# Four graph layers on 1024 nodes: nodes interleaved by pairs, the layer-0 block summed last, layer 3's weights applied behind its sum

## The diff under test

Seven things at once. (1) In pairs of blocks 0 to 2, block 2q+i holds the nodes 256c+2p+i, c the pair's place in `PAIR_ROW`; pair 3 keeps plain blocks. PSUM columns stay in node order, and copies out of PSUM take them with a stride of two. (2) The pairs are reordered, so that the layer-0 nodes lie in block 6 (`HEAD`), which is summed last; four tiles are split instead of three. (3) Layer 0's weights are loaded over ACT's queue; its small products are put between halves of the first tiles, and its second bias rides in a 26th row. (4) More multiplications of zeros, at other places. (5) Layer 1's bias rows are made by ACT and GpSimd, and aggH and aggL by pairs. (6) Layer 2's gamma and beta are folded into its weights on PE. (7) Layer 3's weights are applied behind the sum, in place of the turn back; its bias comes in through the residual, added on GpSimd. Shortened to its core:

```diff
-ORDER = [*range(1, NB), 0]
-EARLY, LATE = range(1, HB), range(HB, NB)
-SPLIT = [3, 4, 5]
+PAIR_ROW = [HALF, HALF + PAIR, PAIR, 0]
+LAST = NQ - 1
+HEAD = NB - 2
+EARLY, LATE = [4, 5], [0, 1, 2, 3, 7]
+ORDER = [*EARLY, *LATE, HEAD]
+SPLIT = [0, 1, 2, 3]
+        def in_blocks(ap, q):
+            if q == LAST:
+                return ap.rearrange("p (i n) -> p i n", i=2)
+            return ap.rearrange("p (n i) -> p i n", i=2)
...
-            sp_.dma_start(w0[:, 0:G0 * E0], t_in["w10"]).then_inc(w10_in, 16)
-            sp_.dma_start(w0[:, G0 * E0:], t_in["w20"]).then_inc(w20_in, 16)
+            act.dma_start(w0[:, 0:G0 * E0], t_in["w10"]).then_inc(w10_in, 16)
+            act.dma_start(w0[:, G0 * E0:], t_in["w20"]).then_inc(w20_in, 16)
...
-            keep_busy(turn, 7)
-            spread_eps()
+            keep_busy(turn, 6)
             layer0_degrees()
             keep_busy(turn, 8)
-            layer0_biases()
             layer0_gather()
-            a1_tile(1)
-            layer0_hidden()
-            pe.wait_ge(eps_ready, 1)
-            for k in EARLY:
-                eps_tile(k)
-            layer0_support()
-            a1_tile(2)
-            for k in LATE:
+            layer0_bias()
+            keep_busy(turn, 2)
+            spread_eps()
+            a1_tile(4, 0)
+            layer0_hidden(0)
+            layer0_hidden(1)
+            a1_tile(4, 1)
+            for g in range(2, G0):
+                layer0_hidden(g)
+            a1_tile(5, 0)
+            layer0_support()
+            a1_tile(5, 1)
+            pe.wait_ge(eps_ready, 1)
+            for k in (*EARLY, *LATE):
                 eps_tile(k)
             layer0_spread()
-            for j in SPLIT:
-                a1_split(j)
-            a1_tile(6)
-            a1_tile(7)
-            eps_tile(0)
-            a1_tile(0)
-            keep_busy(turn, 4)
+            a1_split(0)
+            a1_split(1)
+            a1_tile(7, 0)
+            a1_tile(7, 1)
+            a1_split(2)
+            a1_split(3)
+            eps_tile(HEAD)
+            a1_tile(HEAD, 0)
+            a1_tile(HEAD, 1)
+            keep_busy(turn, 3)
             hidden(0)
             hidden(1)
...
-                if s == 1:
+                if s == 2:
+                    turn_gamma_beta()
                     row_sums()
+                    idle_bank()        # waits for agg_lo 2, keep_busy(acc1[0], 3)
+                if s == 3:
+                    fold_weights()
...
-            turn3(0)
+            pe.wait_ge(xnT_copied, 3)
+            keep_busy(acc1[0], 2)
             neighbour_part(2)
-            transform3(0)
             neighbour_part(3)
-            turn3(1)
-            transform3(1)
-            turn3(2)
-            transform3(2)
-            turn3(3)
-            transform3(3)
...
-                    last = nc.tensor.transpose(blk(out_bank[q], i), blk(oT, 2 * q + i), ident[:, :])
+                    last = mm(blk(out_bank[q], i), blk(oT, 2 * q + i), w3, start=True, stop=True)
...
-            for g in range(2):
-                act.wait_ge(a1_mm, g + 1)
-                a(half(aggH, g), acc1[g][:, :], ACT.Copy).then_inc(agg_hi, 1)
+            for q in range(NQ):
+                if q % 2 == 0:
+                    act.wait_ge(a1_mm, q // 2 + 1)
+                else:
+                    act.wait_ge(agg_lo, q)
+                a(blocks(aggH, q), in_blocks(bank_pair(acc1, q), q), ACT.Copy).then_inc(agg_hi, 1)
...
-            v.tensor_scalar(b1lo[:, :], b1hi[:, :].bitcast(F32), b1sign[:, :], None, ALU.mult).then_inc(w_ready, 1)
-            v.scalar_tensor_tensor(b1R[0:2, :], b1in[:, :], ident[0:2, 1:2], b1lo[:, :], ALU.mult, ALU.add).then_inc(w_ready, 1)
+            a(b1R[0:1, :], b1in[0:1, :], ACT.Copy).then_inc(b1_done, 1)
+            gp.tensor_tensor(b1R[LOROW:LOROW + 1, :], b1in[LOROW:, :], b1hi[LOROW:, :].bitcast(F32), ALU.subtract).then_inc(b1_done, 1)
+            for i in (1, 2, 3):
+                add_tile(i)            # ahead of aggL on DVE
...
-                v.scalar_tensor_tensor(blk(xg, k), blk(r2, k), mv2b[:, k, 0:1], gam, ALU.subtract, ALU.mult).then_inc(xg_done, 1)
-                v.scalar_tensor_tensor(blk(xn, k), blk(xg, k), rs2[:, k:k + 1], bet, ALU.mult, ALU.add).then_inc(xn_done, 1)
+                v.tensor_scalar(blk(xn, k)[:, 0:D - 1], blk(r2, k)[:, 0:D - 1], mv2b[:, k, 0:1], rs2[:, k:k + 1],
+                                ALU.subtract, ALU.mult).then_inc(xn_done, 1)
...
+                a(blk(v3H, k), blk(r3, k), ACT.Copy, scale=rd3[:, k:k + 1])       # in v3_high
+                gp.tensor_tensor(blk(resid, k), b3bc, sq[:, k:k + 1].broadcast_to([P, D]), ALU.mult).then_inc(biased_done, 1)
+                gp.tensor_tensor(two(resid, q), two(resid, q), two(x2, q), ALU.add).then_inc(resid_done, 1)
+                v.tensor_tensor(two(o, q), two(o, q), two(x2, q), ALU.max).then_inc(x3_done, 1)   # in output
```

More of the change, by code:

```diff
@@ L91, in build @@
                                  weights[:, HID + 2 * D:])
-        wsum = sb("wsum", [P, D])
-        rows = sb("rows", [P, HID + 4 * D])
+        fold, wn, ws = sb("fold", [P, P]), sb("wn", [P, PQ]), sb("ws", [P, D])
+        gb_row, gb, sq = sb("gb_row", [1, 2 * D]), sb("gb", [P, 2]), sb("sq", [P, NB])
+        gamma, beta = gb[:, 0:1], gb[:, 1:2]
+        rows = sb("rows", [P, HID + 2 * D])
         wrms = rows[:, 0:HID]
-        b2bc, gam, bet, b3bc = (rows[:, HID + k * D:HID + (k + 1) * D] for k in range(4))
+        b2bc, b3bc = (rows[:, HID + k * D:HID + (k + 1) * D] for k in range(2))
         ident, epsI, eps, eps1 = sb("ident", [P, P]), sb("epsI", [P, P]), sb("eps", [P, 1]), sb("eps1", [1, 1])
-        b1in, b1hi, b1lo = sb("b1in", [2, HID]), sb("b1hi", [2, HID], F32R), sb("b1lo", [2, HID])
-        b1R, onesR, b1sign = sb("b1R", [P, HID], F32R), sb("onesR", [P, P], F32R), sb("b1sign", [2, 1])
+        b1in, b1hi = sb("b1in", [LOROW + 1, HID]), sb("b1hi", [LOROW + 1, HID], F32R)
+        b1R, onesR = sb("b1R", [P, HID], F32R), sb("onesR", [P, P], F32R)
         still = sb("still", [P, HALF], F32R)
@@ L122, in build @@
         a0 = sb("a0", [N0, N0])
-        ma, mas, maf, dd = (sb(s, [N0, G0, N0]) for s in ("ma", "mas", "maf", "dd"))
+        ma, mas, dd = (sb(s, [N0, G0, N0]) for s in ("ma", "mas", "dd"))
+        maf = sb("maf", [ROWS0, G0, N0])
         st0, mv0 = sb("st0", [N0, 6]), sb("mv0", [N0, 2])
@@ L173, in half, with columns, bank_pair, nodes_of @@
         def half(ap, g):
-            return ap[:, g * HALF:(g + 1) * HALF]
+            return ap[:, PAIR_ROW[2 * g] // HALF * HALF:][:, 0:HALF]
+        def columns(ap, q):
+            return ap[:, PAIR_ROW[q]:PAIR_ROW[q] + PAIR]
+        def bank_pair(banks, q):
+            at = PAIR_ROW[q] % HALF
+            return banks[q // 2][:, at:at + PAIR]
+        def in_blocks(ap, q):
+            if q == LAST:
+                return ap.rearrange("p (i n) -> p i n", i=2)
+            return ap.rearrange("p (n i) -> p i n", i=2)
+        def nodes_of(ap, k):
+            return in_blocks(ap, k // 2)[:, k % 2, :]
+        def half_blocks(ap):
+            return ap[:, SPLIT[0] * D:(SPLIT[-1] + 1) * D]
+        def blocks(ap, q):
+            return two(ap, q).rearrange("p (i n) -> p i n", i=2)
         def by_block(ap):
@@ L183, in along @@
             return ap.unsqueeze(2).broadcast_to([ap.shape[0], ap.shape[1], n])
+        at_b2 = sum(FIELDS[s] for s in ("x", "adj", "eye", "pairs", "member", "fusion"))
+        at_sel = at_b2 + FIELDS["b2"]
+        at_b1 = at_sel + FIELDS["select"]
         block = ctx.enter_context(nc.Block())
@@ new lines, in tile, with node_pair, nodes @@
+                sp_.dma_start(raw[:, j, :], lines).then_inc(adj_in[j], 16)
+            def node_pair(q, sem):
+                sp_.dma_start(two(x, q), rows_of(t_in["x"], q).rearrange("(p i) d -> p (i d)", i=2)).then_inc(sem, 16)
+            def nodes(k, sem):
+                sp_.dma_start(blk(x, k), rows_of(t_in["x"], LAST)[k % 2 * P:(k % 2 + 1) * P, :]).then_inc(sem, 16)
+            sp_.dma_start(in0[:, :], t_in["in0"]).then_inc(in0_in, 16)
+            node_pair(2, x_in)
+            tile(4)
@@ L206, in _ @@
+            node_pair(0, x_late_in)
+            node_pair(1, x_late_in)
+            nodes(7, x_late_in)
+            tile(5)
+            sp_.dma_start(s20[N0:N0 + 1, :, :].rearrange("m g d -> m (g d)"), t_in["in0"][0:1, at_b2:at_b2 + G0 * D]).then_inc(b2_in, 16)
+            nodes(HEAD, x_first_in)
+            for j in (0, 1, 2, 3, 7):
                 tile(j)
             sp_.dma_start(w1[:, :], t_in["L1_gnn_W1"]).then_inc(w1_in, 16)
-            sp_.dma_start(b1in[:, :], t_in["L1_gnn_b1"].partition_broadcast(2)).then_inc(w1_in, 16)
@@ L209, in _ @@
-            sp_.dma_start(rows[:, :], t_in["rows"].partition_broadcast(P)).then_inc(w_in, 16)
+            for row in (0, LOROW):
+                sp_.dma_start(b1in[row:row + 1, :], t_in["L1_gnn_b1"].partition_broadcast(1)).then_inc(w1_in, 16)
+            tile(HEAD)
```

(171 more changed lines are left out.)

271 lines of the change are left out of this document (130 added, 141 removed).

## The program it belongs to

```python
h = relu(layernorm(x)); x = x + L0(h, adj)   # only the first 25 nodes: 5 groups, two small graph convolutions
h = relu(layernorm(x)); x = x + L1(h, adj)
h = relu(layernorm(x)); x = x + L2(h, adj)
h = relu(layernorm(x)); x = x + L3(h, adj)

L1: agg = eps * x + adj @ x;  h = silu(rmsnorm(agg @ W1 + b1) * w);  h @ W2 + b2
L2: xn = layernorm(x) * gamma + beta;  s_out, s_in = rsqrt(column sums), rsqrt(row sums) of adj
    softplus(xn @ W_self + (xn - s_out * adj @ (s_in * xn)) @ W_neigh)
L3: relu(s_in * adj @ (s_in * (x @ W.T + b)))      # s_in: rsqrt of the row sums
```

## Baseline

| | before |
|---|---|
| time, median of 3 runs | 106.4 us (105.53 to 106.63) |
| time of the profiled execution | 106.74 us |
| its span, slowest core (core 6) | 104.6 us |
| spans of the 8 cores | 100.3 to 104.6 us |
| mean granted clock of the cores | 0.947 to 0.983 |
| PE busy | 92.6 us (89%) |
| DVE busy | 75.1 us (72%) |
| ACT busy | 52.5 us (50%) |
| POOL busy | 28.2 us (27%) |

### One profiled run, no edit

The page is one execution under the profiler, slowest core; times in us unless marked ns, Lnnn a source line. Parts: engine busy times, 40 slices in busy tenths (PEclk is TensorE's granted clock), DMA queues, the critical chain, the costliest instruction groups (busy, mean ns, idle before and its releaser), DMA issues.

```text
span 104.6 us, 1554 instructions; the slowest of 8 cores (100.3 to 104.6 us)
## 1 busy us (share of the span) xinstructions
PE 92.6 (89%) x479; PEld 71.2 (68%) x479; DVE 75.1 (72%) x252; ACT 52.5 (50%) x122; POOL 28.2 (27%) x43
## 2 busy tenths in 40 slices
PE   4999999999999977969488799999979789999950
PEld 3684579885785435659366688888848569998930
DVE  5372470808697899996999999999846989643170
ACT  3254009996000942661644778647436988631330
POOL 0052030000005000896834434422620340610000
PEclk9999955559999999999999999999999999999999
DMA  2989999998300000000000000000000000000033
GB/s 73 257 250 314 334 295 325 355 313 228 138 1 0 0 0 0 0 0 0 3 0 6 0 0 0 3 0 0 0 0 6 0 0 0 0 0 6 0 100 101
DMA packets 4237, 8.13 MB, mean 78 GB/s; under 512 B 356, under 2 KB 2532, under 8 KB 4230
## 3 DMA queue, kind: packets, MB, share of 16 engines
q1 hardware_dynamic: 4084, 7.97, 25.1%
q10 hardware_dynamic: 146, 0.07, 0.3%
HBM read 7.51 MB, written 0.52 MB: 77 GB/s over the span
## 4 chain that ended last, share of the span: by engine, by line
PE 57%; DVE 25%; issue 8%; ACT 6%; POOL 2%; DVEq 0%
PE turn L223 7%; PE acc L230 5%; PE acc L227 5%; PE acc L228 5%; PE mlp L342 5%; PE acc L237 4%; PE hid L285 4%; DVE rowsum L709 3%; PE turn L295 3%; DVE adjL L698 3%; DVE xn L882 2%; PE acc L252 2%; DVE u L899 2%; POOL rs L1057 2%; PE acc L323 2%
## 5 line engine op out<-in xcount | busy, mean ns | idle before, releaser
L227 PE MATMUL acc<-adjH,v2H 128*128 128x512 f32 (+1 forms) x46 | 17.7, 385 | 0.6 <-ACT v2H L536 0.5
L230 PE MATMUL acc<-adjH,v2L 128*128 128x512 f32 (+1 forms) x46 | 16.4, 356 | 0.4 <-DVE v2L L886 0.4
L228 PE MATMUL acc<-adjL,v2H 128*128 128x512 f32 (+1 forms) x46 | 16.3, 354 | 0.0
L1057 POOL TENSOR_TENSOR rs<-ve,power 128x2 f32<-128x2 f32 (+3 forms) x7 | 6.5, 929 | 34.0 <-DVE ve L723 22.7
L530 ACT ACTIVATE h<-x,sh,rs 128x128 f32<-128x128 f32 x8 | 3.4, 484 | 16.5 <-DVE sh L730 16.5
L223 PE MATMUL turn<-still 128*128 128x512 f32 x25 | 10.1, 563 | 1.5 <-DVE still L738 1.5
L342 PE MATMUL mlp<-weights,sT 128*128 128x128 f32 x64 | 8.8, 281 | 1.9 <-DVE x L921 1.9
L342 PEld LDWEIGHTS mlp<-weights,sT 128*128 128x128 f32 x64 | 7.8, 191 | 3.9 <-issue 1.8
L227 PEld LDWEIGHTS acc<-adjH,v2H 128*128 128x128 f32 x46 | 8.7, 189 | 2.3 <-ACT v2H L536 1.2
L230 PEld LDWEIGHTS acc<-adjH,v2L 128*128 128x128 f32 x46 | 8.7, 188 | 2.1 <-DVE v2L L886 0.8
L237 PE MATMUL acc<-raw,h 128*128 128x512 f32 x20 | 10.0, 633 | 0.0
(11 more groups left out here) (189 smaller groups left out, 198.0 us busy)
## 6 DMA issues: line engine op xcount, KB each, us to landing
raw<-in_adjT SPq DMA_DIRECT2D x8, 512.0 KB, 12.6
w<-in_w SPq DMA_DIRECT2D x2, 640.0 KB, 8.6
rows<-in_rows SPq DMA_DIRECT2D x1, 512.0 KB, 14.2
out<-w SPq DMA_DIRECT2D x4, 128.0 KB, 2.1
weights<-in_weights SPq DMA_DIRECT2D x1, 448.0 KB, 16.6
x<-in_x SPq DMA_DIRECT2D x1, 256.0 KB, 9.2
w<-in_L_gnn_W SPq DMA_DIRECT2D x1, 256.0 KB
x<-in_x SPq DMA_DIRECT2D x1, 192.0 KB, 4.0
```

Source lines behind the costliest of these rows:

```text
L227: mm(dst, sH, mH, start=start, stop=False)
L228: mm(dst, sH, mL, start=False, stop=False)
L230: return mm(dst, sL, mH, start=False, stop=stop)
L1057: return gp.tensor_tensor(dst, src, power[0:dst.shape[0], 0:n], ALU.pow)
```

## Measured

Run time went up by 15.1%.

| | before | after |
|---|---|---|
| time, median of 5 runs | 106.4 us | 122.3 us (121.04 to 122.83) |
| ratio, 95% interval | | 1.151 (1.145 to 1.157) |
| time of the profiled execution | 106.74 us | 122.31 us |
| its span, slowest core | 104.6 us (core 6) | 120.5 us (core 3) |
| spans of the 8 cores | 100.3 to 104.6 us | 111.6 to 120.5 us |

Predicted were 98.8 us, 95.6 to 103.0. PE and POOL are busy some 4 us longer, DVE and ACT as long as before, and the kernel takes 16 us more: most of what grew is waiting.

A forecast was written before the change was run, and what follows sets the result against it. The prediction took the kernel as bound by PE almost from end to end (busy 89% of the span), its early part running slowly. It summed 106.4 - 2.6 - 2.0 - 1.5 - 2.0 + 0.5 = 98.8 us, range 95.6 to 103.0.

The forecast's parts named there:

- Layer 0's products interleaved with wide sums keep the clock up, -2.6 us: PE from 16 to 24 us, clock 0.54: interleaving and two more multiplications by zeros keep the clock up mostly; -2.6 of 3.7 us.
- The bias rows off DVE let PE start earlier, -2.0 us: Layer 1's first product: bias rows made on ACT and GpSimd, sum split by quarters, so PE starts earlier; -2.0 us.
- DVE paces the loop; one operation less and later row sums give -1.5 us: From 40 to 60 us, DVE busy 18.91 of 20: dropping each block's gamma product and moving row sums later gives -1.5 us.
- Layer 3 without its transposes, -2.0 us: Layer 3, between the two large sums: eight products behind the sum replace transposes, and copies and DVE steps go; -2.0 us.
- Five more multiplications of zeros, +0.5 us: Five added multiplications by zeros on PE, mostly placed in waits, were to cost +0.5 us.
- The strongest way to the other side: Clock falls as before or longer, strided copies and second queue delay first sums 3 us, GpSimd residual delays outputs 4: 108 us.
- The chance of 0.04 for slower: Whole kernel: probability 0.04 of slower by over 1%, against 0.91 for faster by over 1% and 0.05 for within 1%.

## Review

### Why the prediction was wrong

The main cause of the outcome is the order of work in the loop over layer 1's blocks: changing that order, and leaving out the three multiplications of zeros in it, took 12.8 of the 15.9 us away. Its largest single part is one DVE operation of 0.34 us. It makes the low part of v2 (v2 is a block's input to layer 2's sum, split into a high and a low part), and the change put it behind the weighting of a later block (the product with the rmsnorm's weights). That weighting needs a product that PE makes in the same step and ACT squares. PE, which asks for the low part in that step, then waits for the whole round. With that one operation put back the changed kernel took 116.2 us, not 122.3; with it alone moved in the kernel before, that took 113.9 us, not 106.4. With the loop's row sums, splittings and zeros also put back the changed kernel took 112.0 us, with the second scale and the folded weights made earlier as well 109.5, and with layer 0's weights back on one queue besides 108.5. The last is ahead of the loop. All of it sums to 13.8 of the 15.9 us.

Point by point:

- *Layer 0's products interleaved with wide sums keep the clock up, -2.6 us.* Wrong on six of the eight cores. Before, the slowest core had a granted clock of 0.54 from 16 to 24 us and 1.00 from there; after, 0.50 in that stretch and 0.64 from 24 to 28. The products took 3.9 and 3.5 us, against 4.1 and 3.5. The low level (half of full, 1.2 of 2.4 GHz) had begun ahead of them in both (0.64 from 12 to 16 us before, with PE busy throughout, and 0.65 after, with PE waiting 1.8 us for the first tile in that stretch), and the work put between them ran at it too. Only cores 5 and 7 show what was meant: there the products took 2.4 and 1.9 us. Half of a tile's sum, on core 3 and on core 5:

```profile
13.83 2.08 PE L289 MATMUL acc<-raw,h 128*128 128x512 f32 x2 [1.83 <-DMA raw<-in_adjT]
```

```profile
11.50 1.12 PE L289 MATMUL acc<-raw,h 128*128 128x512 f32 x2 [0.59 <-DMA raw<-in_adjT]
```

  Those two cores have their first x1 at 45.0 and 45.8 us, the others at 49.9 to 52.0. But the time is that of the slowest core. That wide sums keep the clock up had not been read from any row.
- *The bias rows off DVE let PE start earlier, -2.0 us.* The mechanism was there and worth more than forecast, but nothing of it was left at the loop. The wait for the rows went, and from the end of layer 1's sum to the first x1 it is 9.7 us (42.3 to 52.0) against 13.7 (37.6 to 51.3). But that sum ended 4.7 us later: it started 2.0 us later, had more of its work at the low clock, and waited 1.3 us for DVE's low part of the fourth tile that the change splits, a wait that the kernel before does not have and seven of the eight cores show. Net +0.7 us.

```profile
38.69 0.50 PE L280 MATMUL acc<-adjH,v2H 128*128 128x512 f32 x1 [1.26 <-DVE adjL L756]
```

- *DVE paces the loop; one operation less and later row sums give -1.5 us.* This is the step that failed. The loop took 15.8 us more. I counted DVE's busy time, 18.91 of 20 us, and took what the change removed from it. I did not follow the order: that the low part of v2 had moved to the end of the step, that the weighting ahead of it waits for a product of PE's same step, and that row sums a step later meet no splittings to cover them. DVE sat idle 6.1 us in the step of the row sums on the slowest core (3.6 to 6.1 us on the eight), and its own busy time over the kernel hardly moved (75.1 and 74.8 us).
- *Layer 3 without its transposes, -2.0 us.* Nothing came of it: from the end of layer 2's last sum to the end of the last vector operation it is 19.3 us before (82.9 to 102.2) and 19.3 after (99.0 to 118.3). Layer 3's sum did start 1.7 us sooner behind layer 2 (2.1 us against 3.8), which is about the gain that was forecast. It then took 14.9 us instead of 13.6, 1.3 us of them a wait of PE for the values of the third pair of blocks, and the work behind it took 0.5 us longer. As I read it, with the transposes gone nothing covered the softplus and layernorm of that pair, and they got no faster. A part of that may lie with GpSimd. The first two of DVE's low parts take 0.61 us together, the next two, beside GpSimd's new residual products, 1.23 us:

```profile
101.06 0.61 DVE L1052 SCALAR_TENSOR_TENSOR v2L<-r,rd,v2H 128x128 fp32r<-128x128 f32 x2 [0.74 <-ACT v2H L641]
...
102.57 1.23 DVE L1052 SCALAR_TENSOR_TENSOR v2L<-r,rd,v2H 128x128 fp32r<-128x128 f32 x2
```

```profile
101.42 0.87 POOL L1158 TENSOR_TENSOR xnT<-rows,sq 128x128 f32<-128x128 f32 x2
102.37 0.88 POOL L1160 TENSOR_TENSOR xnT<-xnT,x 128x256 f32<-128x256 f32 x1
```

  The Trainium skill, page "SBUF — State Buffer", section "SBUF: two separate sides", says that a vector operation with two SBUF inputs and a GpSimd operation that reads SBUF exclude each other at a shared pair of ports for the whole instruction. The trace agrees: the low parts have two such inputs and take twice their time. What it cost the kernel was not tried apart.
- *Five more multiplications of zeros, +0.5 us.* Mis-sized: the three behind the row sums alone took 1.5 us on the slowest core, at the low clock, and about 0.9 us on cores at the high one, in a step where DVE and ACT waited for PE.
- *The strongest way to the other side* was named as clock, a second queue and GpSimd, at 108 us. The queue was real (1.0 us), and the clock was low as that path had it, but the loop was not in it. The chance of 0.04 for slower had no ground: several of the seven parts of the change reorder a loop between four engines, and only their durations had been read.

What stays open: the last 2 us of 108.5 against 106.4. On the slowest cores the first x1 comes 2.2 us later, the eight x1 take 1.2 us more, and the rest is 1.4 us shorter; none of this was tried. Of the first, 1.3 us may be PE's wait for the low part of the fourth split tile, which is still there. Row sums, zeros and splittings were put back together (4.2 us for all three, against 2.1 for the splittings alone, in another place), so their shares are not told apart.

### What to carry to other kernels

In a loop that several in-order engines share, an operation costs what stands ahead of it in its queue. Before moving even a 0.3 us operation, write down for each engine what that step waits for and follow it round: if the way comes back to a product of the same step, the step becomes the sum of the round. Busy time says who could pace, and says it only as long as the order keeps the queues fed; a long wait on PE wants queued work on DVE behind it, and work taken out of a gap has to go where another gap is.

### What the runs showed of the hardware

- The clock is a matter of the core and the run: in one execution of the changed kernel cores 5 and 7 ran the first wide sums at 1.1 us a half tile, the other six at 2.0 to 2.1 us. The recorded clock does not always say so: on core 4 it is 1.00 from 12 to 24 us, where a half tile took 2.1 us. The time of one kind of matmul is the surer sign.
- The clock fell a second time around the row sums, on core 3 to 0.52 from 54 to 58 us and 0.62 from 58 to 62. Their 16 products of one column took 3.1 to 3.5 us on cores 0 to 3 and 2.02 us on cores 4 to 7, against 1.95 on core 6 before. After the change the loaded operand has a stride of two in six of the eight blocks, before it had none, so the stride cost at most 0.07 us.
- GpSimd's power of 128x8 takes 1.66 us where most of 128x1 take 0.54 (GpSimd's spans are rough). In a queue that also serves the rms and the layernorm of each block, its place was worth 2.5 us together with that of the folded weights.
